# Two transformer layers on one core: a maximum over partitions by TensorE, probability remainders all on GpSimd, token rows copied by a transfer, and new instruction sequences

## Chip, core and metric

One core of a Trainium2 chip runs the whole program. The metric is device time in microseconds (us) of one execution; lower is better. The engines are TensorE (PE; PEld is its weight load), VectorE (DVE), ScalarE (ACT), GpSimd (POOL) and SyncE (SP), which here only issues transfers.

## What is computed

Input x is 8 x 256 tokens of width 512, float32. Two residual layers follow, each adding an attention branch and a feed-forward branch that read the same normalised tokens:

```python
xn = _layernorm(x)
x = x + _L0_attn_ref(xn, ...) + _L0_ffn_ref(xn, ...)
xn = _layernorm(x)
x = x + _L1_attn_ref(xn, ...) + _L1_ffn_ref(xn, ...)
```

Layer 0's attention has 32 heads of width 16 with one shared key and value head, a causal mask and a linear position bias (ALiBi); its feed-forward is a mixture of 4 low-rank experts of which 2 are taken per token. Layer 1's attention works inside a token (16 x 16 scores over the width of the heads); its feed-forward is gated, 512 to 1792 to 512:

```python
h = jax.nn.silu(gate) * up        # gate, up: x @ (int weights * scale per row)
return _dequant_linear(h, down_wq, down_scale)
```

## The kernel before, in words

Precision is kept by splitting: a float32 operand becomes a float16 high part and a float16 remainder ("low"), and products are summed over the pairs. The work is cut into 4 chunks of 512 tokens (c), 8 batches of 256 tokens (i = 2c + b) for layer 0 and 8 units of 256 tokens (u) for layer 1.

Layer 0, per batch i. Queries lie in `qq[:, b]` as columns by block of 32 tokens and head; its rows are the query parts, the position rows, two rows with the negated row maximum, and from row 64 (`R_HOT`) on one-hot token rows, which with the masked keys in `kk` apply the causal mask. `max_` (TensorE) makes scores for 4 heads x 32 tokens at a time, VectorE reduces them to row maxima `mx`, and `nm0` or `nmT` with a transfer (`nm`) put the negated maxima into the rows. Then for each of 8 groups of 4 heads (g) and each of 3 pieces (w): `exp` on TensorE makes scores, `exp` on ScalarE applies the exponential twice, to `e32` (float32) and to the high part of `probs` (float16), and `exp` on GpSimd or VectorE subtracts the two for the low part. `low_by` decides which: VectorE does the piece w = 2 of the first `LOWS` = 2 batches, GpSimd all others. `e32` has 3 buffers, `probs` 6. `pv` on TensorE multiplies with the values, VectorE divides, `attT`, `outa` and `out` follow.

The first chunk is prepared differently from the later ones: its queries (`q0`) are placed into `qq` by SyncE's transfers and VectorE's copies (`place`), and its one-hot rows by VectorE's copies `hot` (8 of them, n < 4 for the first batch, n > 3 for the second). Later chunks store queries to DRAM (`q`) and gather them (`gather`).

Layer 1's constants are made in four steps during layer 0's first batches: `setup0` (VectorE) multiplies the gate scales `sg` by the up scales `su` and takes the maximum of the absolute products over the free axis into `cmax[:, 0:1]`; `setup1` on GpSimd takes the maximum over the 128 partitions by `partition_all_reduce` into `cmax[:, 1:2]`; `setup1` on VectorE and `setup2` on GpSimd prepare the 48-column weights; `setup3` (VectorE) divides by the maximum. GpSimd issues the loads: `ffn_load` 0 to 7 (gate and up weights), `late` 0 and 1 (`sg`, `su`), `late` 2 to 8 (query weights of layer 1, biases, `down_s`), `ffn_load` 8 to 11 (down weights).

Each engine is one stream, in order. The order is a table by hand, `QUEUES`: for each engine the names of the steps in the order of their first free choice, such as `exp*4 late exp late`. At import, `Plan.run` takes from the five queues the step that can start first by planned costs `US` and the starts given by `p.add`; what it really fixes is each engine's order and which PSUM bank a product uses (A has 2 banks, B 4, E 2, in turns). On the chip the semaphores alone decide when something runs.

Lines that the prediction speaks of, in the kernel before: GpSimd's subtraction L943, VectorE's L1650, `hot` L1489, `partition_all_reduce` L938, GpSimd's `lo` for the output weights L888, `setup0` L1604 to L1607, `place` on SyncE L816 and on VectorE L1557, row maxima on TensorE L1222 and VectorE L1633, exponent products L1250, gate and up products L1344, weight loads L919, other late loads L910.

Of the kernel before, what the change touches and what calls it, by code (L numbers as in the profile page):

```python
# [8 lines left out]
P = 128  # L9
# [36 lines left out]
LOWS = 2  # L46
# [38 lines left out]
POOL_OF = {"xT0": "A", "tok": "A", "kT": "A", "qa": "A", "norm": "E", "norm2": "E", "nm0": "A", "q0": "A", "pv": "A", "attT": "A", "midT": "A", "outa": "A",  # L85
# [13 lines left out]
def groups_of(i):  # L99
# [4 lines left out]
US = {"PE": {"norm": 2.1, "norm2": 0.2, "nmT": 0.15, "nm0": 0.25, "q0": 2.0, "xT0": 0.5, "tok": 2.0, "kT": 0.24, "qa": 1.3,  # L104
# [5 lines left out]
      "DVE": {"zero": 1.07, "pick": 0.9, "masks": 2.2, "norm": 0.2, "scale": 1.3, "tables": 0.6, "place": 0.7, "nm0": 0.3, "scaled": 0.4, "hot": 0.64,  # L110
# [5 lines left out]
             "ln0": 0.9, "ln1": 0.9, "late": 0.68, "setup1": 0.5, "exp": 1.16, "att4": 2.1, "up": 1.18},  # L116
      "SP": {"wo": 1.4, "x_load": 2.4, "tables": 5.0, "q": 0.5, "gather": 2.1, "place": 1.85, "nm": 1.2,
# [4 lines left out]
        xT0*2 tok norm q0 xT0 norm2 xT0 q0 tok q0 kT*2 max*16 q0 max*2 nm0 q0 max*3 exp max exp max*2 q0 exp*2 q0 exp*2  # L122
        pv exp*2 max*2 exp q0 max*2 pv exp*3 pv midT xT0*2 max*4 tok pv xT0*2 max*2 norm2 max*2 nm0 tok max*2 exp max
        exp qa exp q max*3 qa max*2 exp*2 max*4 q max*4 exp pv max qa q exp*2 qa q exp pv nmT exp*3 kT pv*2 exp*2 attT*2
        exp xT0 exp*2 xT0*2 exp max*2 outa max*3 out max*3 pv exp pv max*2 exp outa exp xT0 exp max*2 out exp*2 max*4 pv
        qa exp*2 q qa q exp max*2 pv xT1*2 exp*2 max qa q max exp max tok1 exp pv exp midT gate exp gate nmT pv up exp*2
        up pv exp gate*2 up exp*2 up pv exp*2 kT gate*2 attT*2 up exp*2 pv up tok*2 exp*2 qa max*2 exp outa max*3 q
        max*3 out max*3 exp pv*2 gate max*2 exp up exp outa max*2 exp out max exp pv max exp max*2 half max*2 half2
        half3 pv down half nmT half2 xT0*2 xT1*2 half3 xT0*2 exp*2 tok1 down exp qa exp q qa exp*2 gate q pv exp up midT
        exp qa q exp gate*2 pv exp pv exp up exp kT up attT*2 gate up max*2 exp*2 max pv max*2 outa exp*2 max*4 outa  # L130
        max*2 exp*2 max*2 out max*4 exp*2 pv max out max exp gate pv max*2 midT up exp gate*2 exp up*2 exp*2 pv half exp
        xT1 exp half2 pv exp half3 down nmT exp xT1 exp half half2 half3 exp pv tok1 down pv gate exp*2 up kT exp gate
        pv exp*2 up attT*2 gate up gate max up pv exp*2 tok*2 max qa exp*2 max*4 outa exp max*2 exp max*2 q max*2 out
        max pv max*2 exp*2 max*2 outa max out max exp*2 max pv gate exp gate max exp pv up xT1 nmT exp xT1 exp gate up
        exp up exp pv exp gate pv tok1 exp*2 half exp half2 exp up half3 down half exp*2 pv kT half2 pv exp half3 midT
        down attT*2 gate exp max*2 gate up*2 max*2 pv exp*2 outa max*3 out max*3 exp*2 max outa exp out max exp max*3
        exp pv gate pv max*2 exp up exp max gate max exp*2 up max pv exp max gate nmT exp*2 pv gate exp up*2 xT1*2 exp
        midT pv half exp*2 tok1 gate half2 exp pv exp half3 exp down exp half exp half2 half3 pv down exp up kT gate exp
        gate attT max attT max up*2 exp max*2 exp pv max*2 outa exp max*2 outa max exp max*3 out max*4 exp*2 pv max out
        max*2 exp max gate*2 exp pv exp up*2 exp xT1*2 gate pv exp up gate exp*2 max pv up gate exp tok1 exp half exp*2  # L140
        nmT half2 midT up half3 pv down half exp*2 pv half2 exp gate exp gate pv exp*2 up attT*2 half3 pv exp down outa
        exp*2 out outa exp*2 out pv gate exp*2 up midT up xT1 exp pv exp gate exp xT1 gate pv up exp*2 tok1 up gate
        exp*2 gate exp pv up half exp half2 exp up exp*2 half3 pv down half half2 exp half3 down gate pv*2 gate attT*2
        up*2 gate up outa*2 out*2 gate up xT1 gate*2 xT1 up*2 tok1 gate*2 half up*2 half2 half3 down half half2 half3
        gate down gate up*2 gate up gate*2 up*2 half half2 half3 down half half2 half3 down
# [3 lines left out]
        hi exp*3 midT xT0*2 squares2*2 xT0*2 nm0 exp*3 hi*3 exp q*2 hi exp*2 hi q exp*2 q exp nmT exp*3 kT exp*2 attT*2
        exp xT0 exp xT0*2 exp*6 xT0 exp*4 q*2 exp xT1*2 exp*2 q exp*4 midT nmT gate*2 exp*2 up*2 exp att2 gate mix gate  # L150
        exp*2 kT exp*2 up*2 attT gate*2 attT exp*4 up*2 q exp*2 gate exp*4 up exp nmT xT0*2 xT1*2 xT0*2 exp*5 q gate q
        exp*4 up q midT gate*2 att2 exp*3 kT attT*2 up*2 gate exp*7 up gate exp*3 up gate*2 midT mix exp*3 up*2 exp*3
        nmT xT1 exp*2 xT1 exp*4 gate*2 kT exp up*2 gate att2 attT*2 exp gate exp*2 up*2 exp*4 q exp*4 gate exp gate
        exp*2 xT1*2 gate exp up nmT exp*5 gate up*3 exp*4 kT midT att2 gate attT*2 gate exp*2 up*2 exp*7 gate exp*2 gate
        exp*3 up nmT up exp gate*2 exp*2 xT1*2 midT exp*3 up*2 exp mix exp*3 att2 gate exp up gate kT gate exp attT*2
        exp*4 up exp*3 up gate exp gate exp*3 up xT1*2 exp up gate exp*2 gate exp*2 up gate nmT midT exp up exp*4 gate
        exp*3 attT*2 exp att2 exp*2 up gate up exp*3 gate exp midT xT1 exp*2 up xT1 gate exp gate up exp*2 up*2 exp
        gate*2 exp*4 up exp up exp*2 att2 gate*2 attT*2 up gate up gate xT1 up*2 gate*2 xT1 up gate*2 up gate up*2 att2
# [143 lines left out]
def sp(*step, gap=2.5):  # L302
    return "SP", step, gap
# [1528 lines left out]
```

## Time and profile before

| | us |
|---|---|
| timed runs, three | 619.61, 622.35, 623.94 |
| median | 622.35 |
| the profiled execution | 619.77 |
| its span, first to last instruction | 617.9 |
| mean granted TensorE clock (share of 2.4 GHz) | 0.968 |
| busy: PE, DVE, ACT, POOL | 579.4, 473.1, 383.6, 352.4 |

The profile is one execution, taken by the hardware profiler. A group's row gives its instructions, their busy time and the mean of one; a timeline row gives start, length, engine, line and operands, and in brackets how long the engine was idle before it and for whom it waited ("issue" means for nothing that the profile shows). The chain is followed back from the last instruction, at each step to what released it. Matmuls overlap, so the durations of single ones add up to more than the busy time.

### The profile page before, as it was taken

How to read it: one execution, taken by the hardware profiler on the slowest of the kernel's cores; microseconds unless marked ns; L12 is line 12 of the kernel's file. 1: busy time of each engine (PE TensorE's matmuls, PEld its weight loads, DVE VectorE, ACT ScalarE, POOL GpSimd, SP SyncE). 2: the span in 40 equal slices, each digit the busy share in tenths (PEclk: the TensorE clock that was granted, in tenths of full speed). 3: DMA queues.
4: the chain of work that ended last, by engine and by line, in shares of the span. 5: the costliest groups of instructions: out<-in, count | busy, mean ns of one | idle time of the engine just before them, and what ended most of it. 6: DMA issues, size and time to landing. Idle time of an engine off the chain costs nothing.

```text
span 617.9 us, 14496 instructions
## 1 busy us (share of the span) xinstructions
PE 579.4 (94%) x5687; PEld 426.3 (69%) x5687; DVE 473.1 (77%) x1059; ACT 383.6 (62%) x707; POOL 352.4 (57%) x363
## 2 busy tenths in 40 slices
PE   4897893899999999989999999999999999999997
PEld 4664651567877568766868677858786697678683
DVE  6999983999999959886697679798866667655471
ACT  5488483868866278674768667875676787414130
POOL 5247725744476566584576847864586578524051
PEclk9989796599999999999999999999999999999999
DMA  7115988603546219100500730051002000010000
GB/s 164 42 55 152 201 211 150 64 2 35 57 75 133 30 25 118 41 2 22 53 2 2 85 109 1 4 55 35 1 3 72 18 2 1 18 53 1 18 18 34
DMA packets 79415, 33.44 MB, mean 54 GB/s; under 512 B 55900, under 2 KB 70588, under 8 KB 79348
## 3 DMA queue, kind: packets, MB, share of 16 engines
q1 hardware_dynamic: 73156, 24.09, 22.0%
q0 software_dynamic: 2352, 7.18, 5.5%
q10 hardware_dynamic: 3840, 1.26, 1.1%
q8 instruction: 45, 0.74, 0.5%
q14 instruction: 22, 0.18, 0.1%
HBM read 28.58 MB, written 7.34 MB: 58 GB/s over the span
## 4 chain that ended last, share of the span: by engine, by line
PE 77%; DVE 16%; issue 4%; ACT 1%; POOL 1%; DMA 1%; SPq 0%; ACTq 0%; DVEq 0%; POOLq 0%
PE B_bank L1344 29%; PE B_bank L1365 14%; PE A_bank L1297 7%; PE E_bank L1250 6%; PE A_bank L1270 5%; PE B_bank L1222 4%; PE A_bank L1188 4%; DVE mx L1633 3%; PE A_bank L1126 1%; PE B_bank L1332 1%; PE A_bank L1144 1%; DVE st L1494 1%; PE B_bank L1319 1%; DVE xa L1506 1%; PE A_bank L1281 1%
## 5 line engine op out<-in xcount | busy, mean ns | idle before, releaser
L943 POOL TENSOR_TENSOR probs<-e,probs 128x512 f16<-128x512 f32 x176 | 208.7, 1196 | 119.7 <-ACT probs L1063 119.4
L1344 PE MATMUL B_bank<-xs,wgu 128*128 128x256 f16 x1792 | 208.1, 273 | 0.1
L1062 ACT ACTIVATE e<-E_bank,wn 128x512 f32<-128x512 f32 x192 | 132.6, 690 | 96.3 <-PE E_bank L1250 54.2
L1344 PEld LDWEIGHTS B_bank<-xs,wgu 128*128 128x128 f16 x1792 | 173.5, 98 | 22.4 <-DVE mx L1633 0.2
L1063 ACT ACTIVATE probs<-E_bank,wn 128x512 f16<-128x512 f32 x192 | 132.7, 691 | 0.0
L957 POOL TENSOR_TENSOR hbuf<-hf,hbuf 128x512 f16<-128x512 f32 x56 | 66.2, 1189 | 67.5 <-ACT hbuf L1101 67.3
L1365 PE MATMUL B_bank<-wd,hbuf 128*128 128x512 f16 x448 | 103.1, 379 | 0.0
L1633 DVE TENSOR_REDUCE mx<-B_bank 128x2 f32<-128x448 f32 (+10 forms) x179 | 94.3, 577 | 4.2 <-PE B_bank L1222 4.0
L1111 ACT ACTIVATE ebuf<-B_bank,sgx 128x256 f32<-128x256 f32 x112 | 46.5, 476 | 50.1 <-PE B_bank L1344 49.7
L1365 PEld LDWEIGHTS B_bank<-wd,hbuf 128*128 128x128 f16 x448 | 43.1, 98 | 45.2
L1250 PE MATMUL E_bank<-qq,kk 128*128 128x256 f16 (+1 forms) x320 | 71.1, 301 | 2.7 <-ACT probs L1063 2.6
L1740 DVE SCALAR_TENSOR_TENSOR hf<-ebuf,B_bank 128x512 f32<-128x512 f32 x56 | 37.9, 683 | 37.3 <-ACT ebuf L1111 23.9
L1270 PE MATMUL A_bank<-vv,probs 128*128 128x33 f16 x1536 | 48.7, 178 | 12.2 <-issue 8.1
L1270 PEld LDWEIGHTS A_bank<-vv,probs 128*128 128x128 f16 x1536 | 46.9, 96 | 17.9 <-issue 8.8
L1750 DVE SCALAR_TENSOR_TENSOR hf<-B_bank,sux,hf 128x256 f32<-128x256 f32 x112 | 48.3, 477 | 7.6 <-PE B_bank L1344 7.0
L1222 PE MATMUL B_bank<-kk,qq 128*128 128x256 f16 (+7 forms) x512 | 49.2, 229 | 3.3 <-DVE mx L1633 2.2
L1101 ACT ACTIVATE hbuf<-hf 128x512 f16<-128x512 f32 x56 | 34.6, 637 | 19.3 <-DVE hf L1750 19.2
L1297 PE MATMUL A_bank<-wo,attnT 128*128 128x512 f16 x192 | 46.3, 379 | 0.1
L1222 PEld LDWEIGHTS B_bank<-kk,qq 128*128 128x128 f16 x512 | 34.1, 98 | 15.3 <-DVE mx L1633 4.3
L1250 PEld LDWEIGHTS E_bank<-qq,kk 128*128 128x128 f16 x320 | 29.8, 99 | 16.9 <-ACT probs L1063 3.9
L1659 DVE TENSOR_REDUCE osum<-A_bank 128x128 f32<-128x256 f32 x64 | 26.7, 418 | 12.5 <-PE A_bank L1270 8.5
L1188 PE MATMUL A_bank<-xa,wq 128*128 128x512 f16 x144 | 33.9, 379 | 0.0
(214 smaller groups left out, 684.9 us busy)
## 6 DMA issues: line engine op xcount, KB each, us to landing
x<-in_x SPq DMA_DIRECT2D x20, 256.0 KB, 3.4
qq<-q_parts SPq DMA_DIRECT2D x18, 256.0 KB
out_y<-x SPq DMA_DIRECT2D x16, 256.0 KB, 2.0
xa<-in_x SPq DMA_DIRECT2D x12, 256.0 KB, 4.7
q_parts<-qs SPq DMA_DIRECT2D x48, 64.0 KB, 3.3
wgu<-in_gate_w POOLq DMA_DIRECT2D x4, 448.0 KB, 10.6
wgu<-in_up_w POOLq DMA_DIRECT2D x4, 448.0 KB, 12.2
wd<-in_down_w POOLq DMA_DIRECT2D x4, 448.0 KB, 7.2
```

The lines of the kernel that those rows point to most:

```text
L943: pool.tensor_tensor(probs[:, u % PSLOTS, 1, :], e32[:, w, :], probs[:, u % PSLOTS, 0, :], ALU.subtract).then_inc(s_lop, 1)
L957: pool.tensor_tensor(h_pair(u, 1, i), hf[:, n % 2, :], h_pair(u, 0, i), ALU.subtract).then_inc(s_hl, 1)
L1062: act.activation(e32[:, w, :], psum("exp", i, g, w)[:, :], ACT.Exp, scale=wn[:, 7:8])
L1063: act.activation(probs[:, u % PSLOTS, 0, :], psum("exp", i, g, w)[:, :], ACT.Exp, scale=wn[:, 7:8])\
L1188: mm = pe.matmul(psum("q", c, m)[:, :].rearrange("p (t n) -> p t n", t=NT), wq2[:, k, wpart, m * P:(m + 1) * P], xp[:, :, xpart, k, :], st ...
L1222: mm = pe.matmul(acc[:, g, :], tokens, keys.rearrange("p t k -> p (t k)")[:, 0:width], start=True, stop=True, skip_group_check=True)
L1250: mm = pe.matmul(acc[:, c0:c0 + blocks, :, :], kk[:, b, piece, w, :], tokens[:, t0:t0 + blocks, :, :], start=True, stop=i > 0, skip_group_ ...
L1270: mm = pe.matmul(pvb[:, qt, j, :], probs[:, (3 * n + w) % PSLOTS, part, j * P:(j + 1) * P], vv[:, c % 2, 2 * b + kt, :], start=(kt == 0 an ...
L1297: mm = pe.matmul(psum("out", i, t)[:, :], tokens, wo2[:, k, wpart, :], start=(k == 0 and n == 0), stop=(k == NK and n == 1))
L1344: mm = pe.matmul(psum(name, u, i)[:, a * SEQ:(a + 1) * SEQ].rearrange("p (t n) -> p t n", t=NU), wgu[:, m, k, (2 * i + a) * P:(2 * i + a + ...
L1365: mm = pe.matmul(psum("down", u, t)[:, :], hbuf[:, u % 2, part, i, t * P:(t + 1) * P], wd[:, i, :], start=(i == 0 and part == 0), stop=(i ...
L1633: dve.tensor_reduce(mx[:, i % 2, g0:g0 + count], psum("max", i, n)[:, 0:count * width].rearrange("p (g k) -> p g k", g=count), AX.X, ALU.m ...
```

## The change

It does six things. (1) `LOWS` becomes 0, so all low halves of the probabilities are subtracted by GpSimd. (2) `setup1` on GpSimd goes; `setup0` ends with one more VectorE instruction that spreads the partition maxima over the diagonal of a 128 x 128 tile (`spread`), a new TensorE step `cmax` multiplies it by ones, so that every partition gets all 128 maxima in PSUM (bank kind E), and a new VectorE step `cmax` reduces them. (3) The four `hot` copies of the second batch go; SyncE copies the first batch's rows by one transfer of 64 rows x 16 KB (`hot_copy`), which waits for the first batch's four copies. (4) ScalarE's fifth exponential waits for the first batch's `hot` copies, no longer for the second's. (5) Planned costs and starts are adapted; the cost of SyncE's `q` goes from 0.5 to 2.4. (6) All five sequences in `QUEUES` are written anew.

```diff
-LOWS = 2
+LOWS = 0
...
 QUEUES = {
...
-        start ln0*2 turn*2 ln0*2 norm turn*2 norm2 lo*4 exp*4 late exp late exp ln0*4 exp*2 ffn_load*8 late*7 lo norm2
+        start ln0*2 turn*4 ln0*2 norm late norm2 lo*4 exp*2 lo exp*2 ln0 exp*4 ln0*3 exp*4 ffn_load*8 late*8 norm2 exp*3
...
-            first += [sp("tables"), dve("hot", 4 * i + 3)]
+            first += [sp("tables"), sp("hot", gap=7.0) if i else dve("hot", 3)]
...
+            p.add("SP", ("hot",), dve("hot", 3), sp("place", 0, 0, gap=0.0))
...
-            p.add("POOL", ("setup1",), dve("setup0"))
+            p.add("PE", ("cmax",), dve("setup0"))
+            p.add("DVE", ("cmax",), pe("cmax"))
...
-        sprod = ebuf[:, 1, 0:NI]
+        sprod, spread = ebuf[:, 1, 0:NI], ebuf[:, 1, P:2 * P]
...
+            def hot_copy():
+                sp.wait_ge(s_hot[0], NTB * GT // R_HOT)
+                sp.dma_start(qq[R_HOT:P, 1, :, :, :], qq[R_HOT:P, 0, :, :, :]).then_inc(s_hot[1], 16)
...
-            def setup1():
-                pool.wait_ge(s_cmax, 1)
-                pool.partition_all_reduce(cmax[:, 1:2], cmax[:, 0:1], P, bass.bass_isa.ReduceOp.max).then_inc(s_call, 1)
...
                 if u == 4:
-                    act.wait_ge(s_hot[1], 4)
+                    act.wait_ge(s_hot[0], 4)
...
+            def cmax_():
+                pe.wait_ge(s_cmax, 1)
+                wait_free(pe, "cmax")
+                pe.matmul(psum("cmax")[:, 0:P], ones, spread, start=True, stop=True).then_inc(full("cmax"), 1)
...
-                    pe.wait_ge(s_hot[i], 4)
+                    pe.wait_ge(s_hot[i], 16 if i else 4)
...
-                dve.tensor_reduce(cmax[:, 0:1], sprod[:, :], AX.X, ALU.max).then_inc(s_cmax, 1)
+                link(dve.tensor_reduce(cmax[:, 0:1], sprod[:, :], AX.X, ALU.max))
+                dve.tensor_scalar(spread, identf[:, :], cmax[:, 0:1], None, ALU.mult).then_inc(s_cmax, 1)
+
+            def cmax_():
+                wait_full(dve, "cmax")
+                dve.tensor_reduce(cmax[:, 1:2], psum("cmax")[:, 0:P], AX.X, ALU.max).then_inc(free("cmax"), 1)
...
-                dve.wait_ge(s_call, 1)
+                wait_used(dve, "cmax")
```

In the excerpts of the order below, a row is an instruction, or several alike with their count; `probs<-e,probs` is a subtraction for the low part, `wo<-hbuf,wo` the low part of the output weights, `ISA` a control instruction of GpSimd or, with operands, the all-reduce.

GpSimd, from the second part of `norm2` on, before:

```order
L876 TENSOR_TENSOR wm<-wm,mhalf 128x2
L943 TENSOR_TENSOR probs<-e,probs 128x512 x3
L888 TENSOR_TENSOR wo<-hbuf,wo 128x512
L938 ISA
L938 ISA cmax<-cmax 128x1
L888 ISA
L888 TENSOR_TENSOR wo<-hbuf,wo 128x512 x2
L943 TENSOR_TENSOR probs<-e,probs 128x512 x3
L900 CAST w<-ebuf 128x4x48
```

The same place in the change:

```order
L880 TENSOR_TENSOR wm<-wm,mhalf 128x2
L943 TENSOR_TENSOR probs<-e,probs 128x512 x3
L892 TENSOR_TENSOR wo<-hbuf,wo 128x512
L943 TENSOR_TENSOR probs<-e,probs 128x512
L892 TENSOR_TENSOR wo<-hbuf,wo 128x512 x3
L892 TENSOR_TENSOR wo<-hbuf,wo 64x512
L943 TENSOR_TENSOR probs<-e,probs 128x512 x5
```

The all-reduce and the two control instructions around it are gone, and the last parts of the output weights and the subtractions stand one behind the other.

GpSimd's loads, where the up scales `su` are issued, before (between two subtractions):

```order
L910 DMA sg<-in_gate_s 128x14
L943 TENSOR_TENSOR probs<-e,probs 128x512
L910 DMA su<-in_up_s 128x14
L943 TENSOR_TENSOR probs<-e,probs 128x512
L926 TENSOR_SCALAR rs<-mv 128x1
```

And in the change (the last two of the eight weight loads stand ahead):

```order
L923 DMA wgu<-in_gate_w 128x1792
L923 DMA wgu<-in_up_w 128x1792
L914 DMA su<-in_up_s 128x14
L914 DMA xs<-in_wq 128x4x512
L914 DMA ytmp<-in_bq 128x512
```

The up scales moved from ahead of the weight loads to behind them, just ahead of the query weights.

SyncE, the last placement of the first batch (`x<-wd`), the first of the second (`wd<-wd`), and the load of the second chunk of x (`x<-in_x`), before:

```order
L816 DMA attnT<-wd 16x8x256 x3
L816 DMA x<-wd 16x8x256 x3
L816 DMA wd<-wd 16x8x256 x3
L777 DMA x<-in_x 128x512 x4
L816 DMA hf<-wd 16x8x256 x3
```

And in the change, where `qq<-qq` is the new copy:

```order
L820 DMA attnT<-wd 16x8x256 x3
L820 DMA x<-wd 16x8x256 x3
L777 DMA x<-in_x 128x512 x4
L805 DMA qq<-qq 64x8192
L820 DMA wd<-wd 16x8x256 x3
L820 DMA hf<-wd 16x8x256 x3
```

The load of x and the new copy stand ahead of all four placements of the second batch; the load stood behind the first of them.

## Rows read from the trace of the kernel before

**Rows 1.** The page's first part: busy us, share of the span, instructions.

```profile
PE 579.4 (94%) x5687; PEld 426.3 (69%) x5687; DVE 473.1 (77%) x1059; ACT 383.6 (62%) x707; POOL 352.4 (57%) x363
```

**Rows 2.** Busy time by stretch: start:end, length, busy us by engine, clock, transfers.

```profile
40.00:86.60 46.60, 40.15 (x392) 27.35 (x390) 43.63 (x114) 34.75 (x60) 31.61 (x40) 0.89 0.77 183
86.60:99.80 13.20, 8.58 (x69) 4.17 (x69) 8.38 (x16) 5.75 (x10) 0.40 (x3) 0.91 0.92 145
99.80:119.20 19.40, 11.23 (x111) 7.00 (x112) 12.71 (x31) 12.34 (x23) 17.66 (x21) 0.50 0.74 110
119.20:166.00 46.80, 46.44 (x499) 34.38 (x498) 44.30 (x97) 36.74 (x68) 21.60 (x23) 0.98 0.28 30
166.00:600.00 434.00, 430.82 (x4398) 324.26 (x4397) 325.64 (x702) 271.42 (x509) 263.86 (x252) 1.00 0.21 36
600.00:618.00 18.00, 13.84 (x73) 6.78 (x70) 5.11 (x9) 1.26 (x2) 2.31 (x2) 0.95 0.08 29
```

In rows 2 the engines come in the order PE, PEld, DVE, ACT, POOL; then the granted clock, the transfers' busy share and GB/s.

**Rows 3.** GpSimd's timeline around the all-reduce: start us, length, operation, idle time before.

```profile
85.46 1.16 POOL L888 TENSOR_TENSOR wo<-hbuf,wo 128x512 f16<-128x512 f32 x1
92.47 0.38 POOL L938 PARTITION_ALL_REDUCE cmax<-cmax  x1 [5.85 <-issue]
99.80 2.26 POOL L888 TENSOR_TENSOR wo<-hbuf,wo 128x512 f16<-128x512 f32 x2 [6.95 <-issue]
```

**Rows 4.** The chain that ended last: start us, us, what it was on.

```profile
38.54 1.30 DVE qq L1489 x2
...
51.47 1.44 DVE probs L1650
...
87.76 4.71 issue
92.47 0.38 POOL cmax L938
...
92.92 6.88 issue
```

**Rows 5.** TensorE's timeline where it comes back.

```profile
103.27 0.84 PE L1270 MATMUL A_bank<-vv,probs 128*128 128x33 f16 x24 [8.09 <-issue]
105.83 0.39 PE L1235 MATMUL A_bank<-identf,mx 128*64 128x128 f32 x1 [1.72 <-DVE qs L1548]
```

**Rows 6.** Groups by line (busy us, mean ns), and VectorE's eighth subtraction in its timeline.

```profile
L943 POOL TENSOR_TENSOR probs<-e,probs 128x512 f16<-128x512 f32 x176 | 208.7, 1196 | 119.7 <-ACT probs L1063 119.4
...
L1633 DVE TENSOR_REDUCE mx<-B_bank 128x2 f32<-128x448 f32 (+10 forms) x179 | 94.3, 577 | 4.2 <-PE B_bank L1222 4.0
...
L1650 DVE TENSOR_TENSOR probs<-e,probs 128x512 f16<-128x512 f32 x16 | 12.5, 781 | 0.7 <-ACT probs L1063 0.6
...
111.64 0.69 DVE L1650 TENSOR_TENSOR probs<-e,probs 128x512 f16<-128x512 f32 x1 [0.45 <-ACT probs L1063]
```

**Rows 7.** VectorE's timeline: first placement of the second batch; first instruction of `setup0`.

```profile
57.80 0.65 DVE L1557 COPY qq<-wd 64x2048 f16<-64x2048 f16 x1
...
87.17 0.16 DVE L1604 TENSOR_TENSOR ebuf<-sg,su 128x14 f32<-128x14 f32 x1
```

**Rows 8.** Transfers by line: count, KB each, median us from issue to landing.

```profile
hbuf<-in_wo SPq DMA_DIRECT2D x1, 1024.0 KB, 5.8
xs<-in_wq POOLq DMA_DIRECT2D x1, 1024.0 KB, 18.4
sg<-in_gate_s POOLq DMA_DIRECT2D x1, 7.0 KB, 3.2
bias<-in_bk POOLq DMA_DIRECT2D x1, 8.0 KB, 18.0
```

**Rows 9.** Single lines: query weights' issue, last placement of batch one, gate and up products.

```profile
L910 POOL DMA_DIRECT2D xs<-in_wq x1: 811/811/811, 66.4 to 66.4; - x1
...
37.26 1.83 SPq L816 DMA_DIRECT2D x<-wd  x3
...
L1344 PE MATMUL B_bank<-xs,wgu x1792: 269/273/283, 149.6 to 601.5; 128*128 128x256 f16 x200
```

More of the change, by code:

```diff
@@ L121 @@
     "PE": """
[L122 to L145, printed above, removed]
+        xT0*2 tok norm q0 norm2 xT0*2 q0 tok q0 kT max*4 kT max*12 q0 max*2 nm0 q0 max*2 exp max*3 exp max exp q0 exp*2
@@ new lines @@
+        exp*2 tok max*2 exp qa max exp max*2 q max exp max*2 pv gate max*2 up pv exp*2 max*3 outa*2 exp max*2 out max*2
+        out max exp*2 half half2 pv exp half3 xT1 exp xT0 xT1 nmT exp down half pv xT0 half2 xT0*2 half3 pv down exp*2
+        qa q exp qa exp gate exp*2 q qa gate q exp tok1 pv up exp*2 up kT gate*2 pv midT up exp max attT*2 up exp max pv
+        outa max*3 exp max outa max*3 exp out exp*2 max*4 out exp pv max*3 exp gate*2 exp*2 max up*2 max gate exp pv
+        max*2 midT up pv exp xT1 exp max half half2 exp xT1 pv exp half3 exp down nmT tok1 exp half exp half2 pv exp
@@ new lines @@
+        half3 gate exp*2 down pv gate exp*2 kT up*2 pv exp*2 gate attT up tok max gate exp*2 attT up pv max tok exp max
+        exp max qa exp max*4 q max*2 exp outa out pv max*4 exp pv outa max*2 exp max*2 exp max out max exp*2 pv max gate
+        exp*2 up gate*2 pv exp up*2 xT1*2 exp half exp*2 nmT gate tok1 pv exp*2 half2 half3 exp pv down exp*2 half pv
+        half2 kT up attT exp gate half3 down gate attT up*2 midT exp max exp pv max*4 outa max exp*2 out max*3 exp*2
+        max*2 pv outa exp max*4 exp out gate max*2 exp up exp pv max exp max gate exp pv max exp max up exp gate exp*2
@@ new lines @@
+        nmT pv gate exp up*2 xT1*2 exp*2 half half2 tok1 exp pv midT half3 down gate*2 pv exp gate exp up exp pv half kT
+        half2 exp half3 exp attT down max attT up exp*2 max*2 up exp pv max outa max*2 exp out max exp max*2 outa max pv
+        max*2 exp max exp max*2 out max*3 exp*2 gate*2 max pv exp up*2 exp xT1*2 max exp pv exp gate*2 midT tok1 exp up
+        pv exp max up half half2 half3 down exp*2 nmT gate pv exp half half2 exp up exp*2 pv half3 exp*2 pv gate exp
+        attT*2 down exp gate exp pv exp outa out up outa exp*2 pv out gate up exp*2 up gate midT xT1 up gate exp*2 pv
@@ L146 @@
+        xT1 gate up exp*2 gate pv up half exp*2 up exp half2 half3 exp pv tok1 exp pv down exp half exp half2 exp*2
+        gate*2 half3 down gate pv*2 up attT*2 up*2 outa*2 out*2 gate*2 up*2 xT1*2 gate up gate*2 tok1 up*2 gate*2 up*2
+        half gate half2 half3 down gate half up half2 half3 down gate up*2 half half2 half3 down half half2 half3 down
         """,
     "ACT": """
-        start squares xT0*2 squares*3 tables squares2 xT0*2 q0*3 kT hi*3 kT q0 nm0 q0 hi exp*2 q0 exp*2 mix q0 exp*5 q0
@@ L149 @@
[L149 to L158, printed above, removed]
@@ L488, in plan @@
             p.add("SP", ("tables",), act("tables"), dve("zero", NK - 1))
-            for n in range(8):
-                p.add("DVE", ("hot", n), *([dve("scale"), dve("place", 0, 0)] if n > 3 else [dve("masks")] if n == 3 else [dve("tables")]))
+            for n in range(4):
+                p.add("DVE", ("hot", n), dve("masks") if n == 3 else dve("tables"))
+            p.add("SP", ("hot",), dve("hot", 3), sp("place", 0, 0, gap=0.0))
             for n in range(9):
```

98 lines of the change are left out of this document (56 added, 42 removed).

## Prediction

> **What bounds the kernel now.** I read the page's first part, then a table of busy time by stretch, then GpSimd's own order around the hole that the table shows, the chain that ended last, and TensorE at the end of the hole. TensorE is busy for 579.4 of 617.9 us [rows 1], so what can be won is its 38.5 us of idle time and the time at its lower clock. By stretch the idle time lies early: 434 - 430.82 = 3.2 us from 166 to 600, but 6.4 in 40 to 86.6, 4.6 in 86.6 to 99.8 and 8.2 in 99.8 to 119.2, and in the last of these the granted clock is 0.50, the 1.2 GHz level [rows 2]. GpSimd is busy for 0.40 of the 13.2 us from 86.6 to 99.8. Its timeline says why: it ends a subtraction at 86.62, is idle for 5.85 us without waiting for anybody ("issue"), runs the all-reduce over partitions for 0.38 us, and is idle for 6.95 us, again "issue" [rows 3]. The chain goes through this hole: 4.71 + 0.38 + 6.88 = 12.0 us [rows 4]. TensorE runs out of work in it, idles 8.09 us [rows 5], and comes back at the lower clock.
>
> One rule is weighed here. The two gaps measure 5.85 and 6.95 us [rows 3]. The Trainium skill (GPSIMD Engine Reference, "Instruction dispatch") says that the first call of a freshly loaded GpSimd kernel pays about 6 us for loading its code. By one such load the removal would give back about 6 us; here an ordinary subtraction pays again behind the all-reduce, and the sum goes by both gaps.
>
> **The change, part by part.** The sum is made against the profiled execution, 619.77 us (span 617.9 and 1.9 around it). It lies 2.6 us under the median of the three timed runs, 622.35, and beside their lowest, 619.61; I leave the sum on that scale and let the range take the difference.
>
> 1. *All-reduce off GpSimd.* In the new order nothing that changes GpSimd's code stands between the subtractions, so 5.85 + 0.38 + 6.95 = 13.2 us go from GpSimd [rows 3]. What is late next is GpSimd itself: from 86.6 to 119.2 it has 0.02 + 17.66 us of other work [rows 2], and three of the subtractions that VectorE does in that stretch (the sixth to the eighth of its sixteen, the eighth at 111.64) come to it as well, 3 x 1.196 = 3.6 us [rows 6]. 21.3 us of work in 32.6 can give back at most 11.3; TensorE's idle piece is 8.1, the chain's part 12.0. I take **-10**, between -8 and -13.
>
> 2. *Sixteen subtractions from VectorE to GpSimd, four copies to a transfer.* VectorE loses 16 x 0.781 = 12.5 us, GpSimd gains 16 x 1.196 = 19.1 [rows 6]; the copies are 1.30 us for two [rows 4], 2.6 for four. Eight of the sixteen begin before 119.2. In 40 to 86.6 VectorE is busy for 43.63 of 46.6 us, GpSimd for 31.61 [rows 2]. So 8 x 0.781 + 2.6 = 8.8 us leave an engine that is full, and 8 x 1.196 = 9.6 us go to one with 15 us to spare before 86.6. The chain holds 1.30 us of the copies and 1.44 of one subtraction [rows 4]. TensorE (40.15 us busy) and ScalarE (34.75) are next, so not all of it can show: **-4**, between 0 and -8.8. The other eight lie behind 119, where TensorE idles 0.4 us in 47: nothing.
>
> 3. *Clock.* Without the 8.09 us of idling the 1.2 GHz stretch should shrink. At most half of the 11.23 us that TensorE is busy there can go, 5.6. But GpSimd is busy for 17.66 of those 19.4 us, ScalarE and VectorE for 12.34 and 12.71 [rows 2], so the stretch is not TensorE's to shorten: **-1**, between 0 and -5.6.
>
> 4. *The maximum on TensorE.* One 128 x 128 float32 product, near the transpose of that size at 0.39 us [rows 5], and on VectorE one product of 128 x 128 and one reduction of as much, each under the 0.65 us of a copy sixteen times as long [rows 7]. TensorE holds its product until VectorE has made the input; behind it stand row maxima, for which VectorE is waited for anyway, and exponent products. **+0.5**, between 0.2 and 2.
>
> 5. *The load of the up-projection's scales.* It is not in the change's few words, but the new GpSimd order moves it behind the eight weight loads. A scale load of 7 KB takes 3.2 us to land now; a load of 8 KB that is issued behind the weights takes 18.0 [rows 8]. VectorE's product of the scales waits for it, TensorE's new product for that, and exponent products stand behind both. VectorE is there at 87.17 today [rows 7]; relieved of five subtractions, four copies and (in the new order) five row maxima, it could be there 3.9 + 2.6 + 5 x 0.577 = 9.4 us sooner [rows 6], at 77.8. The query weights, issued at 66.4 where the scales' load now comes just ahead of them, land 18.4 us later, at 84.8 [rows 8, 9]. So the scales are 0 to 7 us late. ScalarE and TensorE should keep VectorE from coming that soon: **+1**.
>
> 6. *The copy of the token rows, 1 MB, by SyncE.* The nearest row is 5.8 us for the 1 MB of Wo [rows 8]. The copy and 1 MB of x now stand ahead of the second batch's four placements in one queue, from where the first batch's last placement has been issued, at 39.1 [rows 9]. The first reader of those placements is VectorE's copy at 57.80 [rows 7]: 18.7 us, which cover two such transfers, 11.6, with VectorE some 5 us sooner. **+0.5**; 5.8 if the cover is gone.
>
> 7. *New orders after 119.* TensorE idles 0.4 + 3.2 + 4.2 us in the 499 us behind 119.2 [rows 2]. A new order can win little of that and lose more: **+1**, between -2 and +6.
>
> Sum: -10 - 4 - 1 + 0.5 + 1 + 0.5 + 1 = -12, and 619.8 - 12 = 607.8: **608 us**.
>
> The second rule stands against this change. A load of 8 KB issued behind the weights lands after 18.0 us, one of 7 KB ahead of them after 3.2 [rows 8]. The Trainium skill (DMA: Bandwidth & Descriptors, "Queues, rings and completion order") says that a transfer engine takes the descriptors of one ring in their order; the trace agrees. By that rule the scales cannot overtake the weights, however small they are, and part 5 would lie near its upper end, which is rival C.
>
> **The rivals.** *C, the scales are late.* VectorE stands still at the product of the scales and TensorE behind it at its new product: up to 7 us in place of 1, 614. For it: the two landing times [rows 8]. Against it: VectorE must really come 9 us sooner, and it is not alone in setting the pace.
>
> *B, slower: GpSimd becomes the bound.* All 19.1 us land on the path and only the chain's 12.0 go: +7.1, with parts 4 to 6 at most +9, so 627 to 629. It decides once GpSimd's idle time before 166, without the two gaps, falls under those 19.1 us. Today that is 15.0 us in 40 to 86.6, 1.7 in 99.8 to 119.2 and 46.8 - 21.60 = 25.2 in 119.2 to 166 [rows 2]. The whole speaks against it; the 1.7 us just behind the hole speak for it.
>
> *E, the transfers take the hole's place.* They keep their engines busy for 0.77, 0.92 and 0.74 of the three stretches up to 119.2 [rows 2], 35.9 + 12.1 + 14.4 = 62.4 of 79.2 us, and the copy's 5.8 make it 68.2. If the query stores and the gather of the third batch cannot move up, the stage shrinks only by the 4 us of part 2, less parts 4 to 7 some 1 us: 619. Against it: the gate and up weights, issued before 66, are first used at 149.6 [rows 9], so they could give way.
>
> *D, more.* GpSimd's work between 40 and 119.2 would be 31.61 + 0.02 + 17.66 + 9.6 = 58.9 us, VectorE's 43.63 + 8.38 + 12.71 - 6.2 = 58.5 [rows 2]. A stage as short as that gives back 79.2 - 58.9 = 20.3: 599.5. For it: VectorE is 94% busy in 40 to 86.6 already. Against it: the two would have to take turns without a pause.
>
> **How the numbers follow.** Forecast, 600 to 611: 0.65. C, 611 to 616: 0.16. D, under 600: 0.06. E, 616 to 621: 0.06. B, 626 to 630: 0.07, about half of it beyond 1%. The range 599 to 616 leaves out E, B and about half of D, 0.16. One per cent of 622.35 is 6.2 us, about what a measurement of this kernel can tell from no change. So faster means under 616.1: 0.65 + 0.16 + 0.06 = 0.87; within it 0.06 + 0.04 = 0.10; slower 0.03.
>
> **What would show it.** Parts 1 and 3 are right if GpSimd has no "issue" gap of several us between 80 and 120, TensorE no idle piece of 8 us there, the granted clock stays near 1 behind it, and the first gate product starts some 12 us before 149.6. Part 2: VectorE waits more for TensorE and ScalarE in 40 to 86. Part 5 or C: VectorE idles ahead of the product of the scales, for a transfer, and TensorE ahead of its new product. Part 6: VectorE idles ahead of the second batch's placements. The whole is wrong where the first gate product comes 12 us early and the end does not: then the new order loses it behind 166, and TensorE's idle time there grows from 3.2 us.

## The result, and the profile after

| | before | after |
|---|---|---|
| median of 16 runs each, us | 621.09 | 619.52 |
| range, us | 619.61 to 623.94 | 618.28 to 621.24 |
| profiled execution: span, us | 617.9 | 618.4 |
| granted clock, mean | 0.968 | 0.970 |

The ratio is 0.9966, 95% interval 0.9954 to 0.9978: 0.3% faster, within the 1% that a measurement of this kernel can tell from no change. The changed kernel was run twice more as a control on other chips: 1.0019 (1.0002 to 1.0036) and 1.0004 (0.9986 to 1.0022). Nothing was won that is larger than what chips differ by. The forecast was 608.

The page's first part, after [rows 1]:

```profile
PE 584.1 (94%) x5689; PEld 427.9 (69%) x5689; DVE 464.0 (75%) x1041; ACT 384.1 (62%) x707; POOL 368.2 (60%) x378
```

TensorE idles 34.3 us in place of 38.5, but it is busy 4.7 us longer for the same products and the two of the new maximum. The stretches say where (start:end, length, busy us of PE, PEld, DVE, ACT, POOL, clock, transfers' share, GB/s), after [rows 2]:

```profile
40.00:86.60 46.60, 40.89 (x368) 26.43 (x369) 39.19 (x103) 27.25 (x48) 33.24 (x42) 0.85 0.77 172
86.60:99.80 13.20, 10.65 (x90) 5.93 (x87) 8.87 (x21) 9.54 (x16) 7.60 (x8) 1.00 0.88 184
99.80:119.20 19.40, 15.83 (x131) 8.45 (x132) 16.97 (x35) 15.84 (x28) 15.94 (x21) 0.51 0.91 125
119.20:166.00 46.80, 44.72 (x514) 33.73 (x513) 42.07 (x90) 34.20 (x62) 30.31 (x30) 0.98 0.38 52
166.00:600.00 434.00, 430.13 (x4376) 323.45 (x4374) 323.01 (x702) 271.77 (x511) 261.74 (x251) 1.00 0.21 36
```

GpSimd's hole at 86.6 to 99.8 is filled (0.40 us busy before, 7.60 now) and TensorE is busier in it (8.58, now 10.65). But from 99.8 to 119.2 the clock is 0.51, the 1.2 GHz level, as it was 0.50 before, and TensorE is busy for 15.83 us there in place of 11.23. GpSimd's timeline where the hole was [rows 3]; the bracket is the idle time before, and whom it waited for:

```profile
86.13 1.16 POOL L892 TENSOR_TENSOR wo<-hbuf,wo 128x512 f16<-128x512 f32 x1
89.14 1.16 POOL L943 TENSOR_TENSOR probs<-e,probs 128x512 f16<-128x512 f32 x1 [1.85 <-ACT probs L1063]
91.51 4.80 POOL L892 TENSOR_TENSOR wo<-hbuf,wo 128x512 f16<-128x512 f32 x4 [1.22 <-ACT hbuf L1013]
```

No "issue" gap is left; GpSimd now waits for ScalarE. Whom ScalarE waits for is in the chain of the same stretch [rows 4]; start us, us, what:

```profile
87.23 0.61 DVE qs L1553
...
88.98 4.46 SPq L763
...
94.11 1.80 SPq L763
...
97.23 3.47 DMA q_parts<-qs
...
101.27 0.68 ACT e L1062
```

Where the chain went through GpSimd's two gaps, it now goes through SyncE's stores of the queries: one issue takes 4.46 us and one 1.80, and the last store lands 3.47 us after its issue, which ScalarE's next query step waits for (by its timeline ScalarE stands idle for 1.08 us of that, and for 2.85 us ahead of the query step before). The stores lead to the gather of the third batch. SyncE's timeline before:

```profile
105.71 2.44 SPq L763 DMA_DIRECT2D q_parts<-qs  x4
108.20 1.22 SPq L834 DMA_DIRECT2D qq<-nmp  x2
110.58 1.40 SPq L826 DMA_DIRECT2D qq<-q_parts  x3
```

and after:

```profile
99.94 7.47 SPq L763 DMA_DIRECT2D q_parts<-qs  x8
107.45 1.35 SPq L838 DMA_DIRECT2D qq<-nmp  x2
110.66 1.41 SPq L830 DMA_DIRECT2D qq<-q_parts  x3
```

The gather (`qq<-q_parts`) is issued at 110.58 before and 110.66 after. This is the line to look at: everything upstream was rearranged, and the third batch still could not start sooner.

A sum used below is *TensorE's loss*: its idle time plus its busy time times (1 - granted clock), added up over windows of 1 us. From 200 to 600 us it grows by another 0.8 to 2.2 us in all kernels but e6 (3.7), so what a kernel loses it has lost by 200. It is one execution's number, and it goes with the end only roughly: the span less the loss to 200 is 571.4 to 574.5 us.

| kernel | gather issued | third batch's maxima | loss to 60 | to 140 | 166 to 200 | to 200 |
|---|---|---|---|---|---|---|
| before | 110.58 | 121.67 | 16.5 | 43.3 | 1.2 | 44.5 |
| after | 110.66 | 122.69 | 20.5 | 42.8 | 3.0 | 46.0 |
| after, second control | 109.38 | 121.46 | 20.5 | 41.7 | 6.1 | 47.9 |
| e1 maximum on TensorE only | 109.97 | 120.70 | 17.0 | 42.9 | 1.2 | 44.1 |
| e3 all-reduce back | 117.77 | 129.73 | 19.7 | 48.7 | 2.8 | 51.5 |
| e4 later weights | 105.63 | 117.48 | 20.9 | 39.9 | 6.0 | 46.0 |
| e13 later `mixb` | 110.11 | 121.79 | 19.8 | 42.1 | 2.4 | 44.6 |
| e14 later weights and `mixb` | 105.70 | 117.66 | 20.7 | 40.4 | 2.4 | 42.9 |

### The profile page after: what moved, and what is told of

Read it like the earlier page. It is cut to its first block, busy times and chain, and to the rows that moved or that the text cites. A ratio compares the mean times of both kernels' runs of the same rounds, so it can differ in the third digit from the quotient of the medians.

```text
span 618.4 us, 14499 instructions
## 1 busy us (share of the span) xinstructions
PE 584.1 (94%) x5689; PEld 427.9 (69%) x5689; DVE 464.0 (75%) x1041; ACT 384.1 (62%) x707; POOL 368.2 (60%) x378
## 4 chain that ended last, share of the span: by engine, by line
PE 83%; DVE 9%; ACT 4%; issue 2%; SPq 1%; POOL 1%; DMA 1%; ACTq 0%; DVEq 0%
PE B_bank L1349 29%; PE B_bank L1370 15%; PE A_bank L1302 8%; PE E_bank L1255 7%; PE A_bank L1275 6%; PE B_bank L1227 4%; PE A_bank L1193 4%; SPq L763 1%; PE A_bank L1144 1%; PE A_bank L1186 1%; PE A_bank L1286 1%; PE B_bank L1186 1%; PE B_bank L1337 1%; PE A_bank L1126 1%; PE E_bank L1259 1%
## 5 line engine op out<-in xcount | busy, mean ns | idle before, releaser
L943 POOL TENSOR_TENSOR probs<-e,probs 128x512 f16<-128x512 f32 x192 | 229.3, 1204 | 103.3 <-ACT probs L1063 103.0
L1255 PE MATMUL E_bank<-qq,kk 128*128 128x256 f16 (+1 forms) x320 | 73.2, 305 | 6.7 <-ACT probs L1063 5.9
L1370 PEld LDWEIGHTS B_bank<-wd,hbuf 128*128 128x128 f16 x448 | 43.1, 98 | 44.6
```

Source lines behind the costliest of these rows:

```text
L943: pool.tensor_tensor(probs[:, u % PSLOTS, 1, :], e32[:, w, :], probs[:, u % PSLOTS, 0, :], ALU.subtract).then_inc(s_lop, 1)
L1255: mm = pe.matmul(acc[:, c0:c0 + blocks, :, :], kk[:, b, piece, w, :], tokens[:, t0:t0 + blocks, :, :], start=True, stop=i > 0, skip_group_ ...
L1370: mm = pe.matmul(psum("down", u, t)[:, :], hbuf[:, u % 2, part, i, t * P:(t + 1) * P], wd[:, i, :], start=(i == 0 and part == 0), stop=(i ...
```

## The experiments

Kernels e1 to e4 shared a chip, and so did e5 to e8, e9 to e12 (e9 a control) and e13 to e16 (e16 a control). Ratios are to the kernel before on the same chip. The first two groups have no control beside them, so against the changed kernel they are known only to within what its own three runs differ by, 0.9966 to 1.0019.

**Parts alone.** e1 is the kernel before with part (2) of the change only:

```diff
 PE:   ... q max max max max
+cmax
 exp pv max ...
 POOL: ... exp exp exp lo
-setup1
 lo lo exp ...
```

> The kernel before with one part of the change: the maximum over partitions by TensorE, the old sequences otherwise (VectorE keeps 16 subtractions and 8 copies). Theory T (the query stores, held up by the weight loads, took the hole's place): the hole's 12 us are replaced in part, 1 to 6 us faster than before, 615 to 620. Theory S (the hole is worth its 10 us, but the new sequences lose it ahead of 87 us): 8 to 12 us faster, 609 to 613. Theory L (GpSimd is late with the moved subtractions): as S, since none is moved here.

Measured: 619.45, ratio 0.9958 (0.9942 to 0.9974), 2.5 us. The hole is gone (in its place GpSimd waits 8.33 us for ScalarE, up to 99.04), and the gather is issued at 109.97 in place of 110.58. So under the old order, 13 us taken from GpSimd moved the third batch by 0.6 us; the chain there runs through SyncE's issues, one of them 2.61 us long. Theory T held.

e2 is the kernel before with all subtractions on GpSimd, each moved one right behind its group's second:

```diff
-LOWS = 2
+LOWS = 0
```

> The kernel before with the other part alone: all low halves on GpSimd, each of the 16 right behind its group's second one in the old GpSimd sequence. Theory L: 3 to 8 us slower than before. Theories T and S: within 2 us of before, since VectorE gives as much as GpSimd takes and the hole stays.

Measured: 623.62, 1.0019 (1.0001 to 1.0037). Taking 12.5 us from VectorE alone gains nothing; it costs about 1 us. Theory L, which asked for 3 to 8, fell.

e3 is the changed kernel with the all-reduce back on GpSimd:

```diff
-PE, DVE:  ... cmax ...
 POOL: ... norm2 exp exp exp lo
+setup1
 exp lo lo lo lo
```

> The changed kernel with the all-reduce back on GpSimd at its old place behind the first low part of the output weights, all other parts and the new sequences kept. Theory T: the hole and the wait for the query stores lie beside each other, 0 to 5 us slower than the changed kernel. Theory S: the hole comes on top of what the sequences lose, 8 to 12 us slower, 628 to 632. The profile should show the hole beside the stores under T.

Measured: 627.57, 1.0098 (1.0073 to 1.0122). GpSimd's timeline shows the hole again:

```profile
97.32 0.38 POOL L944 PARTITION_ALL_REDUCE cmax<-cmax  x1 [10.49 <-issue]
104.65 1.14 POOL L949 TENSOR_TENSOR probs<-e,probs 128x512 f16<-128x512 f32 x1 [6.96 <-issue]
```

The gather comes at 117.77. Under the new sequences the removal is worth 5 to 8 us, between what T (0 to 5) and S (8 to 12) asked for, and all the rest of the change costs about as much: e3 is 6 us over the kernel before.

**What sets the third batch's start.** e4 issues the eight gate and up weight loads behind GpSimd's 26th subtraction, so that they don't lie in front of the query stores:

```diff
 POOL: ... ln0 exp exp exp exp
-ffn_load*8
 late*8 ... ln0 setup2 exp exp
+ffn_load*8
 ln0 exp exp exp ...
```

> The changed kernel with the eight loads of gate and up weights issued later by GpSimd, behind its 26th subtraction (about 105 us) instead of the 12th; their first use is at 148. Theory T: ScalarE's wait for the query stores at 101 us goes, 5 to 10 us faster than the changed kernel, 609 to 615. Theories S and L: within 2 us of the changed kernel.

SyncE's timeline:

```profile
95.44 6.90 SPq L766 DMA_DIRECT2D q_parts<-qs  x8
102.38 1.35 SPq L841 DMA_DIRECT2D qq<-nmp  x2
105.63 1.41 SPq L833 DMA_DIRECT2D qq<-q_parts  x3
```

The gather is 5.0 us sooner than after, and the third batch's maxima 5.2 us sooner. The query weights, no longer queued behind the gate and up weights, land after 5.7 us in place of 18.2, and the first eight stores take 4.87 us to issue in place of 9.98. So GpSimd's loads did hold the stores, and the stores the third batch.

But the time is 619.56, 0.9954 (0.9936 to 0.9973): level with the changed kernel's first run, and up to 4 us under its controls. The theory in the size that was put (T, 5 to 10 us) fell; what it said of the gather stood. In the profiled executions the 2.9 us of lead at 140 are gone at 200. The wait there is the same in both, 3.05 us (3.04 after); what differs is that in e4's execution the clock then fell to 1.2 GHz, 3.0 us more. The second control, which is the changed kernel itself, shows the same fall (6.1 us lost from 166 to 200), so it is not shown that the earlier start itself was given back.

e7 gives the queries three buffers, so that ScalarE waits less for a store:

```diff
-        qs = sb("qs", [P, 2, 2, CHUNK], F16)
+        qs = sb("qs", [P, 3, 2, CHUNK], F16)
```

> The changed kernel with three buffers for the queries of later chunks (qs) in place of two, so that ScalarE's third query step no longer waits for the store of the first (2.85 us at 97.9, and 1.08 ahead of the fourth). Theory T' (the wait for the stores, which the weight loads hold up, took the hole's place on the path): TensorE's idle piece of 2.55 us ahead of 99.75 goes, the row maxima of the second batch end 2 to 4 us before 104.6, and the time falls by 2 to 4 us. Rival (what is won at 100 is given back by the 1.2 GHz stretch and the next waits before 140, as with the later weight loads): within 1 us of 619.5.

Measured: 622.60, 1.0023 (1.0004 to 1.0042). TensorE's idle piece at 99.75 shrinks from 2.55 to 1.01, and this stands in its timeline instead:

```profile
111.36 0.61 PE L1255 MATMUL E_bank<-qq,kk 128*128 128x256 f16 x2 [5.05 <-DMA qq<-nmp]
```

TensorE, ahead now, waits 5.05 us for the row maxima's transfer, which SyncE issues behind the last query store, at 107.54 (107.45 after). The compute was not the limit; SyncE's queue was. The rival held.

e5 asks whether GpSimd is the limit from 100 to 125, by leaving nearly all of the second batch's subtractions out:

```diff
+                cols = slice(0, 16 if i == 1 else HG * P)
```

> The changed kernel, in which GpSimd's 24 subtractions of the second batch (i = 1) are done on 16 of 512 columns only; the rest of that batch's low halves is left over from the first batch, so this part of the computation is left out. It asks which engine sets the pace from 100 to 125 us, where TensorE ran at 1.2 GHz for 16.4 of 20 us in the changed kernel and GpSimd was busy for 16.5, VectorE for 17.6. Theory G (GpSimd paces that stage, so that VectorE's subtractions, moved to it, kept the removed hole's time): 24 times about 1 us of GpSimd go, third batch's row maxima start 4 us or more before 122.7, and the time falls by 4 us or more, to about 615. Theory V (VectorE, ScalarE and the query stores pace it): those maxima come within 2 us of 122.7 and the time stays within 1.5 us of the changed kernel's 619.5.

Measured: 620.54, 0.9997 (0.9977 to 1.0017); third batch's maxima at 121.13 in place of 122.69. Theory V: GpSimd does not pace that stage.

e8 gives ScalarE's `hi` steps back their old places:

```diff
 ACT: kT hi kT hi hi
-hi hi
 q0 nm0 q0
+hi
 exp*4 q0 mix exp q0
+hi
 exp*3 ...
```

> The changed kernel with ScalarE's scaling of the query weights (hi) ordered as in the kernel before: two of its last three steps behind the first batch's query steps, so that the fourth of these, q0(0,3), no longer stands behind eight long activations, and GpSimd's matching step three subtractions later. Theory S (the new order of ScalarE loses time at the start: last placement of the first batch issued at 39.75 us in place of 37.26, VectorE idle for 3.63 us): that placement is issued 2 us sooner, the first exponent products start near 38.9 in place of 40.6, and the time falls by 1 to 3 us. Rival (the start has slack, since later waits take it up): within 0.8 us of 619.5.

Measured: 621.97, 1.0012 (0.9995 to 1.0029). The placement is issued at 37.72 (39.75 after; 38.69 to 40.29 in all traces with the changed kernel's ScalarE start) and the first exponent product starts at 39.36 (40.61; 39.55 to 41.15): the placement moved as expected, and it is worth nothing, since the loss to 60 is 21.7. What costs the 4 us ahead of 60 (20.5 against 16.5 before) is therefore not this order alone.

**The wait at 177 us.** In the changed kernel, TensorE's only long idle piece behind 125 is

```profile
177.45 1.92 PE L1349 MATMUL B_bank<-xs,wgu 128*128 128x256 f16 x16 [3.04 <-DVE hf L1750]
```

and VectorE's timeline ahead of it has an instruction that took 1.13 us before:

```profile
172.53 3.75 DVE L1603 TENSOR_SCALAR midz<-lm,wm 128x256 f16<-128x256 f32 x1
```

while GpSimd runs subtractions and the four issues of the down weights without a pause. e6 moves those issues five subtractions later, e10 ahead of the string:

```diff
 POOL: ... exp up up exp
+ffn_load*4            (e10)
 up up
-ffn_load exp ffn_load exp ffn_load*2 exp up exp*4
+exp*3 up exp*4
+ffn_load*4            (e6)
```

> The changed kernel with GpSimd's four loads of the down weights issued together five subtractions later, so that they no longer lie between subtractions beside VectorE's scaling of midz, which took 3.75 us there (172.5 to 176.3; the same instruction took 1.13 in the kernel before) and ahead of which TensorE idled 3.04 us at 177.45. Theory P (VectorE's instruction is held up by GpSimd's string of issues and subtractions): the instruction takes under 1.5 us, TensorE's idle piece there shrinks by 2 us or more, and the time falls by 1.5 to 3 us, to about 617. Theory N (VectorE is full in that stretch and the piece comes back elsewhere, or the instruction is long for another reason): the time stays within 1 us of 619.5.

> The changed kernel with the four loads of the down weights issued together one subtraction and two steps of layer 1 earlier (ahead of the last two products' remainders), so that none lies between GpSimd's subtractions beside VectorE's scaling of midz, and none collides with the next chunk's x as the later place did. Theory P (VectorE's long instruction of 3.75 us and TensorE's 3.04 us behind it come from GpSimd's string of issues and subtractions, and cost the end): the instruction takes under 1.5 us, TensorE's idle time from 166 to 200 falls from 3.0 to under 1.5, that from 200 to 600 stays under 1.5, and the time falls by 1.5 to 3 us against the control. Theory N (VectorE is full there): within 1 us of the control.

e6: 622.65, 1.0017 (1.0001 to 1.0034). The instruction takes 1.13 or less and the idle piece is 1.22 us, as expected. But the later down weights now meet the next chunk's x. VectorE's timeline:

```profile
197.73 0.69 DVE L1501 BATCH_NORM_STATS2 st<-xa 128x6 f32<-128x512 f32 x1 [1.47 <-DMA xa<-in_x]
...
200.85 0.69 DVE L1501 BATCH_NORM_STATS2 st<-xa 128x6 f32<-128x512 f32 x1 [2.22 <-DMA xa<-in_x]
```

and TensorE idles 2.65 us at 202.33 for the maxima queued behind. Moved, not removed.

e10: 623.24, 1.0040 (1.0022 to 1.0058); control 622.32. Theory P fell as it was put. VectorE's timeline:

```profile
170.99 6.75 DVE L1604 TENSOR_TENSOR lm<-lm,gate 128x256 f32<-128x256 f32 x1
177.78 0.35 DVE L1605 TENSOR_SCALAR midz<-lm,wm 128x256 f16<-128x256 f32 x1
```

and GpSimd's:

```profile
171.85 2.28 POOL L959 TENSOR_TENSOR hbuf<-hf,hbuf 128x512 f16<-128x512 f32 x2
174.09 3.37 POOL L945 TENSOR_TENSOR probs<-e,probs 128x512 f16<-128x512 f32 x3
```

`midz` is short, and the instruction ahead of it takes 6.75 us: it ends 0.3 us after GpSimd's string of five instructions (174.09 + 3.37 = 177.46). A string alone does not do this. In e6 GpSimd runs four instructions without a pause and without an issue, and VectorE gets in between them:

```profile
170.60 2.28 POOL L959 TENSOR_TENSOR hbuf<-hf,hbuf 128x512 f16<-128x512 f32 x2 [3.36 <-ACT hbuf L1103]
172.84 2.51 POOL L945 TENSOR_TENSOR probs<-e,probs 128x512 f16<-128x512 f32 x2
```

```profile
171.82 1.34 DVE L1604 TENSOR_TENSOR lm<-lm,gate 128x256 f32<-128x256 f32 x1
173.20 1.13 DVE L1605 TENSOR_SCALAR midz<-lm,wm 128x256 f16<-128x256 f32 x1
```

The kernel before, e1 and e2 show the same (1.36 to 1.37 us, then 1.13). What e10 has is the issues right ahead of the string, and VectorE's instruction starts (170.99) while they are under way:

```profile
169.57 2.26 POOL L928 DMA_DIRECT2D wd<-in_down_w  x4 [2.72 <-DMA qq<-kk]
```

In all 18 traces, `lm` and `midz` of the second chunk take 1.4 us or less where they start beside GpSimd's arithmetic or with GpSimd idle. They take 2.3 (e3), 3.7 to 4.0 (seven traces) and 6.6 to 6.8 us (e10 to e12) where they start while GpSimd is issuing the down weights. So the issues do matter, and e10 failed as a remedy because it left them where VectorE's instruction starts. Why such an instruction then waits through several of GpSimd's is not shown.

The Trainium skill (SBUF — State Buffer, "Who interferes with whom") says that an instruction of VectorE with two SBUF operands contends with one of GpSimd that reads SBUF, and that the later of the two blocks until the first has finished. The trace of e6 agrees: `lm` starts beside GpSimd's second instruction and ends 0.28 us behind it. The trace of e10 does not, and the measurement decides: there VectorE's instruction starts 0.86 us ahead of the string and ends behind its last.

e11 is e4 with e10's edit, e12 also has three query buffers:

> Both: the gate and up weights issued behind the 26th subtraction, which moved the third batch's gather from 110.7 to 105.6 us and its maxima from 122.7 to 117.5, and the down weights at the earlier place. Theory E2+P (the transfers set the third batch's start; what later weights won there was given back at VectorE's long instruction and the clock behind it): 3.5 to 6 us faster than the control, 614 to 616. Theory C (the 1.2 GHz stretches give back whatever is won, wherever it is won): within 1.5 us of the control, although the third batch starts 4 us or more sooner.

> The same with three buffers for the queries of later chunks. With the weights out of the stores' way, ScalarE's third query step no longer waits for a store: theory E2 expects the gather 1 to 3 us sooner than in the run without it and the time 0 to 3 us less; theory C the same time.

Measured: e11 620.76, 0.9998 (0.9983 to 1.0013); e12 620.73, 0.9994 (0.9975 to 1.0013); control 1.0019. Both start the third batch 3 to 4.7 us sooner than the control, and both lose 6.1 to 6.7 us from 166 to 200, with the same instruction at 6.6 to 6.7 us. 1.6 us less than the control: neither theory's number. Against e10, which has the same hold-up, e11 is 2.5 us faster, so the later weights do reach the end in part. The third buffer brought nothing: e12's gather comes 1.6 us behind e11's, not 1 to 3 ahead of it.

**Taking the hold-up off TensorE's path.** e13 leaves GpSimd alone and puts VectorE's held instructions behind the gate steps that TensorE waits for:

```diff
 DVE: ... att4 gate up up
-mixb
 gate gate attT attT
+mixb
 max up pv ...
```

> The changed kernel with one edit in VectorE's order: mixb of the second chunk (scaling of lm, then midz) behind the two gate steps and the two attT steps that follow it, in place of ahead of them. Theory H (GpSimd's unbroken string of instructions holds up VectorE's instructions on two SBUF operands there, 3.75 us in the changed kernel and 6.75 with the down weights ahead of the string; TensorE then idles 3.05 us for the gate steps behind it): TensorE's idle time from 166 to 200 falls from 3.05 to under 1.5, and the time by 1.5 to 3 us against the control of this call. Rival N (the loss comes back in the next wait, since VectorE is 97% busy from 160 to 200): the idle time moves to 200 to 240 or VectorE's other instructions lengthen; time within 1 us.

> The same edit on the changed kernel with the gate and up weights issued behind the 26th subtraction, which starts the third batch 4 to 5 us sooner. Theory H: the lead that this kernel had at 140 us (2.9 us less lost by TensorE than in the changed kernel) is kept beyond 200, and the time falls by 4 to 6 us against the control, to 614 to 616. Rival N: within 2 us of the control.

> The same with the down weights' loads at the earlier place and three query buffers: theory H expects a lead of 4 us at 166 (as these edits gave without the later mixb, where 3 us of it were lost between 166 and 200), and 5 to 7 us less than the control. Rival N: within 2 us.

| | us | ratio (95%) | against the control |
|---|---|---|---|
| control | 621.83 | 1.0004 (0.9986 to 1.0022) | |
| e13 | 620.42 | 0.9977 (0.9961 to 0.9992) | -1.4 |
| e14 | 616.80 | 0.9924 (0.9897 to 0.9950) | -5.0 |
| e15 | 616.53 | 0.9920 (0.9893 to 0.9947) | -5.3 |

VectorE's timeline in e14:

```profile
170.79 0.69 DVE L1753 SCALAR_TENSOR_TENSOR hf<-ebuf,B_bank 128x512 f32<-128x512 f32 x1 [0.53 <-ACT ebuf L1114]
...
173.87 1.36 DVE L1605 TENSOR_TENSOR lm<-lm,gate 128x256 f32<-128x256 f32 x1
175.26 0.35 DVE L1606 TENSOR_SCALAR midz<-lm,wm 128x256 f16<-128x256 f32 x1
```

The two held instructions take 1.7 us together in place of 5.1. TensorE's idle time from 166 to 200 is 2.4 us and not under 1.5, so N holds for a part; but it comes in pieces of up to 1.44 us and the clock stays up, and the lead of the earlier third batch (e14 against e13: 3.6 us) reaches the end. Theory H holds in the main, in that the wait was worth taking off the path; what holds VectorE up is told above, and is not a string alone. e13 gained 1.4 us where 1.5 to 3 were asked for, hardly clear of the noise; e14 and e15 gained what was asked for against the control (e14's absolute 614 to 616 was missed by 0.8). e14 and e15 beat both kernels, by 0.8%.

## Why the prediction was wrong, point by point

*Part 1, the step that failed.* The 13.2 us went from GpSimd as forecast. Wrong was "what is late next is GpSimd itself". Next were the query stores on SyncE and the gather behind them, held up by GpSimd's loads (e4), and they were due at the same 110.6 us as before. With the order of before the removal moved the gather by 0.6 us (e1), with the new order, which needs GpSimd more, by 7.1 (e3 against after); the end moved by 2.5 us and by 5 to 8. The -10 was the size of the hole, not that of the path around it. The sign that was named for this part, the first gate product 12 us before 149.6, came 1.7 us before it, at 147.9. (Of the 13.2 us, 1.1 were GpSimd's wait for VectorE's maxima, ready at 87.76 by rows 4; the all-reduce cost the chain's 12.0.)

*Part 2* (-4): the subtractions measured +1 by themselves (e2); the four copies were not tried apart. VectorE did become emptier in 40 to 86.6, 39.19 against 43.63 us, but the first batch came later: the first exponent product starts at 40.61 against 38.84, and TensorE had lost 4 us more by 60; e2 alone lost 1.8 more there.

*Part 3* (-1): nothing came. The clock stretch stayed. Since other engines and transfers set the pace there, TensorE at 1.2 GHz filled its idle time (11.23 us busy, now 15.83) rather than set the end.

*Part 4* (+0.5): the two rows of the product on TensorE took 0.40 us, VectorE's spread 1.25, where the text took it to be under 0.65, and its reduction 0.28, and TensorE did not idle ahead of the product. The upper end of 2 was too low in another order: in e1 TensorE idled 4.02 us there for the spread.

*Parts 5 and 6* (+1, +0.5): VectorE's product of the scales came at 90.89 and waited for no transfer, and it had no idle time ahead of the second batch's placements. The copy itself took 10.2 us to land where 5.8 were assumed, within its cover. Rival C did not come, since VectorE was not 9 us sooner there but 4 us later (87.17 before). That was luck: the scales landed at 88.9 (issued at 72.04, 16.9 us to land), behind the time at which VectorE came before.

*Part 7* (+1, -2 to +6): the rest of the change, with the hole left in, costs 6 us (e3 against before); 4 of TensorE's loss lie ahead of 60, where the text did not look, and 1.9 between 166 and 200, at VectorE's held instruction. So the +1 of this part was mis-sized too. By the table the stage of the hole did give something, 22.3 us lost from 60 to 140 in place of 26.8, and these two places took it back. The 4 us ahead of 60 are not idle time: up to there TensorE idles 13.9 us in place of 14.8, but loses 6.6 to the 1.2 GHz level in place of 1.7 (the granted clock from 40 to 50 is 0.66, before 1.00); the first control has 14.8 and 5.4. What brings the clock down there is not shown.

*The rivals.* E gave 619 and named the mechanism: stores and gather of the third batch cannot move up. It got 0.06. What was said against it, that the weights "could give way", was true of their first use and no evidence about the order in which they are issued; e4 is the kernel in which they do. E had the place, but that its 619 fits the end is luck, since the sum that leads there did not come: its 4 us of part 2 did not come, and the give-back at 170 was not in it. B fell with e5: GpSimd is not the bound of that stage.

## What to carry to other kernels

Ahead of costing a hole at its length, look for the next thing that is due at the same time on every queue, transfers first: here one row (the gather's issue time) told what 13 us were worth. Check a gain at two places, where it arises and at the end; a lead that is gone 50 us later was taken by some other wait, or by the clock in the one execution that was profiled. Here the earlier start and the shorter wait add up: 5.0 us together (e14), 1.4 for the later `mixb` alone (e13), 2.5 for the later weights with the hold-up in place (e11 against e10). Where GpSimd issues transfers between or ahead of its own arithmetic, keep VectorE's instructions on SBUF operands off the path there. Moving the subtractions to GpSimd did not by itself lengthen them (e2: 1.37 and 1.13 us, as before); the new order, with the issues beside them, did.

## What the runs showed of the hardware

An instruction of VectorE that takes 0.42 us in e15 takes 1.34 in the changed kernel and 6.75 in e10, by what GpSimd does beside it: nothing, a part of two instructions of arithmetic, or issues of transfers and then a string of five.

The granted clock does not answer the same idle time in the same way. In two executions of the same changed kernel TensorE idled 3.05 and 3.04 us for the same instruction. Stretches from 176 to 180, first control:

```profile
176.00:180.00 4.00, 3.36 (x63) 3.18 (x64) 3.97 (x10) 0.47 (x1) 1.10 (x1) 1.00 0.94 168
```

second control:

```profile
176.00:180.00 4.00, 3.78 (x29) 2.79 (x30) 3.07 (x7) 0.63 (x1) 0.86 (x2) 0.50 1.02 184
```

In one the clock stayed at 2.4 GHz and the span is 617.6; in the other it fell to 1.2 GHz, 3.0 us more were lost, and the span is 620.4. The timed runs of both spread over 619 to 625. In six traces TensorE idles 3.04 or 3.05 us ahead of this instruction; the clock fell behind it in two (e4 and the second control) and stayed in four (after, the first control, e7, e8). So the same idle piece on this path costs 3 or 6 us, and one profile shows only one of the two. Why the clock fell in some and not in the others stays open.
